# Row maxima of the first attention computed two at a time on the upper and lower rows of TensorE

**Profile.** One profiled execution on the slowest core, in us unless ns is written; L12 is line 12 of the kernel. 1 busy time (PEld: TensorE's weight loads), 2 busy tenths in 40 slices (PEclk: granted clock), 3 DMA queues, 4 the chain that ended last, 5 costly groups with the idle time before them and its releaser, 6 DMA issues. The chain is left out here.

```text
span 5090.4 us, 115530 instructions
## 1 busy us (share of the span) xinstructions
PE 4873.3 (96%) x33636; PEld 2498.8 (49%) x33636; DVE 4096.8 (80%) x8742; ACT 3113.8 (61%) x4636; POOL 1024.1 (20%) x828
## 2 busy tenths in 40 slices
PE   7799999999999999999999999999899989899899
PEld 4333333333333333333333333333688867688776
DVE  7588888888888888888888888897688844688755
ACT  5366666666666666666666666666666722566621
POOL 3311111111111111111111111110433310233210
PEclk8699999999999999999999999999899999999999
DMA  6422212122222221221212211122300000000000
GB/s 197 87 51 59 57 51 56 50 57 59 52 55 55 53 56 51 59 56 51 56 50 57 59 51 51 50 54 62 109 1 0 13 6 0 19 0 0 21 25 21
DMA packets 255914, 243.96 MB, mean 48 GB/s; under 512 B 86413, under 2 KB 199249, under 8 KB 253905
## 3 DMA queue, kind: packets, MB, share of 16 engines
q1 hardware_dynamic: 244592, 214.83, 16.1%
q0 software_dynamic: 8976, 26.77, 2.6%
q10 hardware_dynamic: 2256, 1.21, 0.1%
HBM read 210.72 MB, written 31.72 MB: 48 GB/s over the span
## 5 line engine op out<-in xcount | busy, mean ns | idle before, releaser
L840 DVE TENSOR_REDUCE group_max<-shared_ps 128x1 f32<-128x512 f32 x4048 | 2672.0, 686 | 388.7 <-PE shared_ps L588 316.6
L755 ACT ACTIVATE probs<-scores 128x1024 f32<-128x1024 f32 x2048 | 1986.8, 1022 | 985.5 <-DVE scores L815 707.1
L588 PE MATMUL shared_ps<-keys,max_queries 96*128 96x512 bf16 x4052 | 1406.8, 382 | 1.9 <-DVE group_max L840 1.0
L615 PE MATMUL scores<-queries,keys 98*128 98x512 bf16 (+3 forms) x4096 | 1224.5, 370 | 4.6 <-ACT probs L755 2.9
L630 PE MATMUL out_ps<-probs,values 128*17 128x512 f32 x8192 | 1078.9, 598 | 5.3 <-ACT probs L755 0.6
L588 PEld LDWEIGHTS shared_ps<-keys,max_queries 96*128 96x128 bf16 x4052 | 389.0, 96 | 1095.6 <-DVE group_max L840 599.4
L309 POOL TENSOR_TENSOR near_window<-near_bias,one_f 128x1536 bf16<-128x1536 f32 x128 | 351.6, 2747 | 2736.3 <-DVE max_parts L834 2127.8
L615 PEld LDWEIGHTS scores<-queries,keys 98*128 98x128 bf16 x4096 | 366.1, 98 | 304.6 <-ACT probs L755 60.6
L1608 ACT ACTIVATE sim_prob<-sim_prob,shift,norm 128x256 f32<-128x256 f32 x512 | 300.6, 591 | 23.7 <-DVE shift L1810 22.8
L641 PEld LDWEIGHTS shared_ps<-block_q,block_table 96*128 96x128 bf16 x4096 | 235.5, 114 | 106.5 <-issue 66.1
L641 PE MATMUL shared_ps<-block_q,block_table 96*128 96x32 bf16 x4096 | 274.6, 233 | 0.2
(11 more groups left out here) (206 smaller groups left out, 5700.8 us busy)
## 6 DMA issues: line engine op xcount, KB each, us to landing
keys<-k_parts SPq DMA_DIRECT2D x384, 96.0 KB, 2.1
values<-v_wide SPq DMA_DIRECT2D x448, 68.0 KB, 1.9
keys<-k_parts SPq DMA_DIRECT2D x384, 64.0 KB, 2.0
keys<-k_parts SPq DMA_DIRECT2D x128, 132.0 KB, 2.4
head_q<-q_parts POOLq DMA_DIRECT2D x96, 128.0 KB, 5.3
keys<-k_parts SPq DMA_DIRECT2D x384, 32.0 KB, 1.8
queries<-q_parts SPq DMA_DIRECT2D x768, 16.0 KB, 1.7
max_queries<-q_parts SPq DMA_DIRECT2D x762, 16.0 KB, 1.6
```

The source lines that it names most:

```text
L588: mm = pe.matmul(bank, max_queries[par][:, t * P:(t + 1) * P], keys[par][0:ROWS, (t + TPC * g) * P:(t + TPC * (g + 1)) * P], start=True, s ...
L615: mm = pe.matmul(out[:, 0:cut], keys[par][:, tile * P:(tile + 1) * P], queries[par][:, 0:cut], start=True, stop=True)
L755: act.activation(probs[s % 4][:], scores[s % 2][:], ACT.Exp).then_inc(exp_done, 1)
L840: dve.tensor_reduce(group_max[par][:, k:k + 1], bank, AX.X, ALU.max).then_inc(max_read, 1)
```

**Old kernel.**

| quantity | value |
|---|---|
| median of 3 runs | 5090.53 us (5085.51 to 5097.7) |
| span of the profiled execution | 5090.4 us |
| PE matmul busy | 4873.3 us (96%) |
| DVE busy | 4096.8 us (80%) |
| ACT busy | 3113.8 us (61%) |
| maximum products on PE (L588) | x4052, 1406.8 us |
| maxima on DVE (L840) | x4048, 2672.0 us, idle before them 388.7 us |
| exponentials on ACT (L755) | x2048, 1986.8 us, idle before them 985.5 us |

**Computes.**

```python
B, L, E, H, K = (1, 4096, 256, 16, 64)      # the shapes that the inputs give; D = E // H = 16
qh = qh / math.sqrt(d)
scores = jnp.einsum('bhid,bhjd->bhij', qh, kh)
rel = jnp.clip(pos[None, :] - pos[:, None], -K, K) + K
bias_r = jnp.einsum('bhid,rd->bhir', qh, rel_pe)
bias = jnp.take_along_axis(bias_r, rel, axis=-1)
attn = jax.nn.softmax(scores + bias, axis=-1)
out = jnp.einsum('bhij,bhjd->bhid', attn, vh)
```

**Patch.** The stacking of parts is reordered, and the operands of the maximum products get 16 more rows behind the two rows of the row maximum. A maximum product with an even number contracts rows 0 to 63 (four products of parts), one with an odd number contracts rows 64 to 113 (three products of parts, and two rows of zeros against ones). The maximum is thus taken of a product with two or three of the six terms left out; the scores themselves keep all six. The products are issued in pairs, with both banks waited for ahead of the first. A turn is now: weighted values, a pair of maximum products, four scores, a pair of maximum products, and then the bias products in turns 0 and 1. The near products of the pairs behind the scores come ahead of the two main products, those of the other pairs behind them. On DVE the near additions of a turn all stand behind its first maximum, and the division of the chunk before moves from slots 1 and 2 to slots 6 and 7. The keys and the maximum queries take one DMA more for each piece or load.

```diff
-Q_PARTS = (0, 0, 0, 1, 1, 2)
-K_RUNS = (3, 2, 1)
+Q_PARTS = (0, 0, 0, 1, 2, 1)
+K_RUNS = (3, 1, 2)
...
+EXTRA = ROWS + MROWS
+ALL_ROWS = EXTRA + D
+MAX_HALVES = (slice(0, 64), slice(64, ALL_ROWS))
+MAX_Q_ROWS = ((0, 0), (D, 0), (2 * D, 0), (3 * D, 1), (4 * D, 0), (5 * D, 0), (EXTRA, 1))
...
-    NEAR_SLOTS = {30: 2, 31: 3, 2: 4, 3: 5, 14: 10}
+    NEAR_SLOTS = {29: (2, 3), 1: (4, 5), 13: (10,)}
...
-        max_queries = [sb(f"max_queries{i}", [ROWS, CH], BF16) for i in range(2)]
+        max_queries = [sb(f"max_queries{i}", [ALL_ROWS, CH], BF16) for i in range(2)]
...
+                sp.dma_start(keys[par][EXTRA:ALL_ROWS, a * P:b * P],
+                             k_parts[bass.ds(h, 1), 0:D, bass.ds(c * CH + a * P, (b - a) * P)]
+                             ).then_inc(keys_in[par][j], 16)
...
+            def max_tile(par, k, bank, near_stands=False):
+
+                t, g = k % TPC, k // TPC
+                rows = MAX_HALVES[k % 2]
+                return pe.matmul(bank, max_queries[par][rows, t * P:(t + 1) * P],
+                                 keys[par][rows, (t + TPC * g) * P:(t + TPC * (g + 1)) * P],
+                                 start=not near_stands, stop=True, skip_group_check=True)
...
+            def max_pair(n, par, k, banks, near_first):
+
+                max_waits(n, par, k)
+                near = bool(near_of(k))
+                if near and near_first:
+                    for i in range(2):
+                        max_near(par, k + i, banks[i], opens=True)
+                for i in range(2):
+                    mm = max_tile(par, k + i, banks[i], near_stands=near and near_first)
+                    if not near or near_first:
+                        mm.then_inc(max_ready, 1)
+                if near and not near_first:
+                    for i in range(2):
+                        max_near(par, k + i, banks[i]).then_inc(max_ready, 1)
...
-                mm = pe.matmul(out[:, 0:cut], keys[par][:, tile * P:(tile + 1) * P],
+                mm = pe.matmul(out[:, 0:cut], keys[par][0:EXTRA, tile * P:(tile + 1) * P],
...
-                bank_free(n, bias, "max", slot)
-                bank = shared("max", slot)
+                for i in range(2):
+                    bank_free(n, bias, "max", slot + i)
+                banks = (shared("max", slot), shared("max", slot + 1))
+                near_first = slot % 4 == 2
...
                     pv_quad(n, par, turn)
-                    for i in range(4):
-                        slot = 4 * turn + i
-                        if slot == ROWS_SLOT and ahead:
...
-                        max_slot(n, par, bias, slot, ahead)
-                        for c in SLOT_SCORES[i]:
-                            if turn < QUADS - 2:
-                                score(n, par, 4 * (turn + 2) + c)
-                            elif ahead:
-                                score(n + 1, 1 - par, 4 * (turn - QUADS + 2) + c)
+                    if 4 * turn == ROWS_SLOT and ahead:
...
+                    max_slots(n, par, bias, 4 * turn, ahead)
+                    for c in range(4):
+                        if turn < QUADS - 2:
+                            score(n, par, 4 * (turn + 2) + c)
+                        elif ahead:
+                            score(n + 1, 1 - par, 4 * (turn - QUADS + 2) + c)
+                    max_slots(n, par, bias, 4 * turn + 2, ahead)
                     if bias and turn < 2:
                         bank_free(n, bias, "bias", turn)
                         make_bias(n + NEXT_GEN, (par + NEXT_GEN) % 2, turn)
...
-                    if before and slot in (1, 2):
-                        (invert, finish)[slot - 1](n - 1)
-                    if slot in NEAR_SLOTS:
-                        if NEAR_SLOTS[slot] >= 4:
-                            near_add(n, NEAR_SLOTS[slot])
+                    for s in NEAR_SLOTS.get(slot, ()):
+                        if s >= 4:
+                            near_add(n, s)
                         elif ahead:
-                            near_add(n + 1, NEAR_SLOTS[slot])
+                            near_add(n + 1, s)
+                    if before and slot in (6, 7):
+                        (invert, finish)[slot - 6](n - 1)
```

More of the change, by code:

```diff
@@ L45 @@
 MROWS = 2
+EXTRA = ROWS + MROWS
+ALL_ROWS = EXTRA + D
+MAX_HALVES = (slice(0, 64), slice(64, ALL_ROWS))
+MAX_Q_ROWS = ((0, 0), (D, 0), (2 * D, 0), (3 * D, 1), (4 * D, 0), (5 * D, 0), (EXTRA, 1))
+MAX_QUERY_DMAS = 16 * len(MAX_Q_ROWS)
+KEY_DMAS = 16 * (len(K_RUNS) + 1)
 VW = D + 1
@@ L324, in attend @@
     TOTAL = HEADS * CHUNKS
-    SLOT_SCORES = ((0, 1), (2, 3), (), ())
     ORDER = (5, 6, 7, 8, 0, 9, 1, 10, 2, 11, 3, 4, 12, 13, 14, 15, 16, 17, 18, 19, 20, 31,
@@ L332, in attend @@
     NEAR_PAIRS = tuple(NEAR_SPANS)
-    NEAR_SLOTS = {30: 2, 31: 3, 2: 4, 3: 5, 14: 10}
+    NEAR_SLOTS = {29: (2, 3), 1: (4, 5), 13: (10,)}
     ROWS_SLOT = 20
     MAX_GROUPS = TPC * (TILES // TPC)
-    CLEARED = 12
+    CLEARED = 14
     VALUE_SPANS = (((0, 8), (8, 8), (16, 8), (24, 8)), ((0, 4), (4, 8), (12, 8), (20, 8), (28, 4)))
@@ L418, in load_max_queries @@
             h, c = place(n)
-            for t, which in enumerate(Q_PARTS):
-                eng.dma_start(max_queries[par][t * D:(t + 1) * D, :],
+            for row, which in MAX_Q_ROWS:
+                eng.dma_start(max_queries[par][row:row + D, :],
                              q_parts[bass.ds(h, 1), which * D:(which + 1) * D, bass.ds(c * CH, CH)]
@@ L501, in _ @@
             pool.memset(one_b[:], 1.0).then_inc(cleared, 1)
+            for i in range(2):
+                pool.wait_ge(cleared, CLEARED - 2 + i)
+                pool.memset(max_queries[i][ROWS:EXTRA, :], 0.0).then_inc(cleared, 1)
             pool.wait_ge(cleared, CLEARED)
@@ L570, in bank_free, with max_waits @@
                     pe.wait_ge(sum_read, m + 2)
-            def max_group(n, par, k, bank, first=False):
+            def max_waits(n, par, k, first=False):
                 t, g = k % TPC, k // TPC
@@ L576, in max_group @@
                     pe.wait_ge(window_ready, n + 1)
+                    pe.wait_ge(cleared, CLEARED)
                 if k == 0 or first and k == TPC:
-                    pe.wait_ge(max_queries_in[par], (n // 2) * QUERY_DMAS + QUERY_DMAS)
+                    pe.wait_ge(max_queries_in[par], (n // 2) * MAX_QUERY_DMAS + MAX_QUERY_DMAS)
                 if first and k == TPC:
-                    pe.wait_ge(keys_in[par][0], 48)
+                    pe.wait_ge(cleared, CLEARED)
+                    pe.wait_ge(keys_in[par][0], KEY_DMAS)
                 if t == 0:
@@ L584, in max_group, with near_of @@
                         if a <= last_tile < b or (g == 0 and j == 0):
-                            pe.wait_ge(keys_in[par][j], (n // 2) * 48 + 48)
-                near = {0: [(0, t + 1, P), (1, t + 2, 0)],
+                            pe.wait_ge(keys_in[par][j], (n // 2) * KEY_DMAS + KEY_DMAS)
+            def near_of(k):
+                t, g = k % TPC, k // TPC
+                return {0: [(0, t + 1, P), (1, t + 2, 0)],
                         TILES // TPC - 1: [(TPC - 1, t, 2 * P)]}.get(g, [])
-                mm = pe.matmul(bank, max_queries[par][:, t * P:(t + 1) * P],
-                               keys[par][0:ROWS, (t + TPC * g) * P:(t + TPC * (g + 1)) * P],
-                               start=True, stop=not near)
@@ L591, in max_group @@
-                for i, (pos, slab, u) in enumerate(near):
-                    mm = pe.matmul(bank[:, pos * P:(pos + 1) * P], near_window[par][:, slab, u:u + P],
-                                   ident_b[:], start=False, stop=i == len(near) - 1)
-                mm.then_inc(max_ready, 1)
+            def max_tile(par, k, bank, near_stands=False):
+                t, g = k % TPC, k // TPC
+                rows = MAX_HALVES[k % 2]
+                return pe.matmul(bank, max_queries[par][rows, t * P:(t + 1) * P],
+                                 keys[par][rows, (t + TPC * g) * P:(t + TPC * (g + 1)) * P],
+                                 start=not near_stands, stop=True, skip_group_check=True)
@@ new lines, in max_near, with max_group @@
+            def max_near(par, k, bank, opens=False):
+                mm = None
+                for i, (pos, slab, u) in enumerate(near_of(k)):
+                    mm = pe.matmul(bank[:, pos * P:(pos + 1) * P], near_window[par][:, slab, u:u + P],
+                                   ident_b[:], start=opens and i == 0, stop=True, skip_group_check=True)
+                return mm
+            def max_group(n, par, k, bank, first=False):
+                max_waits(n, par, k, first)
+                mm = max_tile(par, k, bank)
+                mm = max_near(par, k, bank) or mm
+                mm.then_inc(max_ready, 1)
@@ L614, in score @@
                 out = scores[s % 2][:, c % 2, :]
-                mm = pe.matmul(out[:, 0:cut], keys[par][:, tile * P:(tile + 1) * P],
```

(35 more changed lines are left out.)

**Predicted.** PE was taken to bound the attention, with DVE capping the gain at 3.3 us per chunk. A net 0.18 us per turn gave 180 us over 128 chunks, cut to 160 us for bank waits: 4930 us, between 4780 and 5110 us.

**Outcome.** The edit cost 4.1% of the run time.

The changed kernel takes 5301.66 us (5299.01 to 5302.78), the kernel before 5091.82 us in the same runs. The ratio is 1.0414 with a 95% interval of 1.0399 to 1.0429: it is slower by 210 us. The profiled execution spans 5301.1 us.

A forecast was written before the change was run, and what follows sets the result against it.

The forecast's parts named there:

- PE sets the pace: In the attention, PE bounds a chunk of eight turns: busy 26.29 us of 26.37 us, DVE 23.04 us, clock 1.00.
- The saving of a plain turn: Per plain turn of 2.82 us: 0.36 us saved by pairing, less 0.18 us for row-split changes, net 0.18 us.
- A pair: Two maximum products side by side on separate PE rows: 0.26 us, a little over one product of 0.22 us.
- Two more changes between whole-array and split-row products: On PE in each turn: about 0.09 us per change, about 0.18 us per turn, set against the pairs' saving.
- The multiplication of the plain turn's saving by eight turns: The net 0.18 us per turn was taken as 1.4 us per chunk and 180 us in 128 chunks.
- the statement that the change leaves every read of DVE in place: Claimed DVE's reads stay as they were while the streaming time of maximum products on PE halves.
- the 20 us that were set aside for waits for two free banks at once: PE's waits for both banks of a pair would take back some of the 180 us, leaving 160 us.
- The way to a slower kernel that was named: Row-split changes cost 0.2 us each, DVE's reads delay the second pair: 0.05 us lost per turn, 5140 us; slower: 0.19.

**Why the prediction was wrong.**

The measured cause: the change moved the additions of the near bias on DVE in front of two of a chunk's 32 maxima, those of slots 29 and 1 in the diff, and the transposes of the chunk's sum and the first bias products on PE need the PSUM banks of just these two maxima. PE then waits about 1.1 us for the transposes and 1.2 us for the bias products, once each in nearly every chunk (126 and 119 times), and behind such waits its clock drops to 1.2 GHz for some microseconds. With the additions alone put back to their old places the changed kernel took 5019.89 us, some 280 us less. With the additions alone moved, the kernel before took 5439.82 us, a ratio of 1.070. With the additions one slot later, still two together but behind the two maxima, the changed kernel took 5021.86 us, so that their place, and not their number in a row, is the cause.

Point by point:

- That PE sets the pace and has 26.29 us of work in a chunk of 26.37 us was right. PE's work fell to 24.65 us, and the time rose because PE had to wait.
- The saving of a plain turn was forecast at 0.18 us and measured at 0.22 us, from 2.82 to 2.60 us. With pairs on all 96 rows the turn is 2.82 us again, so the half rows bring it. A pair was put at 0.26 us and takes 0.32 us to the next product; the four maximum products of a turn, each up to the next product of another kind, went from 0.97 to 0.64 us, 0.33 us saved for 0.36 us forecast. Two more changes between whole-array and split-row products were put at 0.09 us each. Scores followed by a half-row pair take 0.97 us, by a full-row pair 0.87 us, which makes 0.10 us for one change; the other cannot be read apart from the pair's 0.32 us. The Trainium skill, in "TensorEngine Tiling (Array Packing)", section "Key Properties", says that a change of tiling mode drains TensorE. These 0.10 us agree with it.
- The multiplication of the plain turn's saving by eight turns was mis-sized. With the additions put back to their old places a chunk went from 26.28 to 25.72 us, 0.56 us and not 1.4 us. Three of the eight turns (the third, fourth and seventh) give 0.2 us each. The second and the last gain 0.06 us; the first, fifth and sixth, which hold bias products, near products and the row maximum, gain nothing or lose up to 0.12 us. PE waits for DVE's reads of banks in that kernel, 44.4 us in all before maximum products and 18.3 us before bias products. It gained 66 us where 160 us were forecast.
- The step that failed is the statement that the change leaves every read of DVE in place, with the 20 us that were set aside for waits for two free banks at once. The reads stayed in number, but those of slots 29 and 1 now stand behind two additions each. The sum priced only the pairs' own banks, for which PE's maximum products wait 36.9 us in all in the changed kernel, and gave the move of the near additions no term. The diff showed it: the same three banks serve the transposes and the bias products, and DVE takes its instructions one behind the other (in the chunk's last turn the maximum of slot 29 starts at 1524.65 us, behind 0.75 us of additions, though its product had started at 1522.57 us), so whatever is put ahead of a maximum can delay the product three uses later. That term is 284 us of waits.
- The clock had no term either. It had been 1.00 in a whole chunk; the profile after has stretches at about half, worth 0.6 us per chunk. The Trainium skill, in "TensorE: Matmul & The Clock Gate", section "A second HAM failure mode: psum-queue depth-cycling", describes a kernel whose PE idles briefly while it cycles through PSUM banks and whose clock swings between its two levels. The trace agrees: 0.55 from 1501.7 to 1509.3 us, behind a wait of 1.27 us for a bank.
- The way to a slower kernel that was named, changes between row splits at 0.2 us each and a loss of 0.05 us in each turn, was not the one that came: the one change that can be read apart costs 0.10 us, and the plain turn gained 0.22 us.

What stays open is what decides how often the clock falls: with the last turn's additions alone put back, so that only the bias products wait, the falls came more often (a mean clock of 0.94 against 0.97 from 200 to 3450 us), and the time stayed at 5299.08 us. Nor was the changed kernel run with full rows and the additions in their old places, so that the share of the half rows in the gain of 66 us is known for the plain turn only.

**What to carry to other kernels.**

When work is reordered on an engine that frees shared banks, follow the rotation: for each moved instruction, ask which bank is read behind it and which product on the other engine takes that bank next. A bundle of several edits needs a term for each; here one line of slot numbers cost some 280 us and hid a gain of 66 us that the rest brought. A new wait can cost more than its own length: with 142.4 us of waits of the bias products left, and none of the transposes, the kernel took 279 us more than with all the additions put back, and its clock fell in over half of the chunks.

**What the runs showed of the hardware.**

PE's clock fell to 1.2 GHz in a kernel that waits some 1.2 us for one bank in most chunks: with only the last turn's additions put back the mean clock of one chunk was 0.83, and the chunk took 30.28 us instead of 26.65 us. Four kernels have a wait of 0.8 to 1.3 us before a chunk's first bias products: the changed one, the kernel before with the additions moved, the changed one with full rows, and the one just named. The records of the granted clock show 26, 57, 76 and 81 falls in their attention, and 239 of these 240 begin within 2.5 us of the start of bias products that had just waited. In the kernel before and in the two with all the additions behind the maxima of slots 29 and 1 the longest such wait is 0.2 us; their mean clock from 200 to 3450 us is 1.00.

Two products on separate rows, 0 to 63 and 64 to 113, run side by side: both together show 0.39 us, against 0.60 us for two on all 96 rows.
